# Last chunk of a state-space layer: the second norm from sums taken in pieces, weights on another queue, results in half passes

## What was changed

For the last chunk alone: SyncE no longer loads the weights of tiles 2 to 15; GpSimd issues them on its own queue after its last product. The tiles go through six PSUM banks in place of two. The transposes of e are counted in three pieces of 8, 5 and 3 tiles; by piece, ScalarE sums e*e and VectorE sums e*r, while later tiles are still computed, and TensorE sums e by matmuls of one column. From these three sums the mean and variance of `ff * e + r` follow in operations on 128 x 4 values, with reciprocals on VectorE in place of logarithm and exponential on ScalarE; no pass over the data is needed for them. The result is `c1 * e + (rq * r + nmr)` with c1 = ff * rq: ScalarE (tb 0, 2) and GpSimd (tb 1, 3) form the bracket in halves of 1024 columns, VectorE adds the rest, and each half is stored by itself. The steps at which SyncE transposes r and stores the last block of the chunk before move by a few.

```diff
+RT_LAST = (120, 121, 121, 123, 123, 125, 125, 127, 127, 127, 127, 127, 128,
            128, 129, 136)
...
+PIECES = ((0, 8), (8, 13), (13, 16))
...
+def rest_in(kt):
+    if kt < 2:
+        return "wr%d" % kt, 16
+    return "wp%d" % (kt % 4), (kt + 2) // 4 * 16
...
+            s.ps_late = lambda kt: (
+                pb[:, 512 + kt % 6 * 512:1024 + kt % 6 * 512] if kt % 6 < 2
+                else pa[:, (kt % 6 - 2) * 512:(kt % 6 - 1) * 512])
+            s.ps_se = pb[:, 0:NTB]
...
     def e_last(s, kt):
-        return s.g[:, kt % NG, kt // NG % 2, :]
+        if kt < 2 * NG:
+            return s.g[:, kt % NG, kt // NG, :]
+        return s.C_rep[:, kt % NG, kt // NG % 2, :]
...
-            if c == NCH and st == 0:
-                s.load_w_rest(e, 2)
-                s.load_w_rest(e, 3)
-            if c == NCH and st == S_FFN:
-                for kt in range(NKT):
-                    s.sync_et_last(e, kt)
-                    if kt + 4 < NKT:
-                        s.load_w_rest(e, kt + 4)
-            if r2_at(k, 6):
+            if r2_at(k, 6) and c < LAST:
                 s.sync_out(e, *r2_at(k, 6))
-        e.wait_ge(S["out_st"], NCH * NTB * 16)
+            if r2_at(k, 9) and c == LAST:
+                s.sync_out(e, *r2_at(k, 9))
+        for i in range(NDT):
+            if LAST * STEPS + RT_LAST[i] >= NK:
+                s.sync_rt(e, LAST, i)
+        for kt in range(NKT):
+            s.sync_et_last(e, kt)
+        for i in range(2 * NTB):
+            tb, half = divmod(i, 2)
+            row = LAST * TL + tb * 128
+            col = slice(half * DM // 2, (half + 1) * DM // 2)
+            e.wait_ge(S["o_ev_v"], i + 1)
+            e.dma_start(out=s.out_d[row:row + 128, col],
+                        in_=s.r2_late[tb][:, col]
+                        ).then_inc(S["out_st"], 16)
+        e.wait_ge(S["out_st"], (LAST * NTB + 2 * NTB) * 16)
...
     def sync_et_last(s, e, kt):
         S = s.sem
-        n = LAST * NKT + kt
         e.wait_ge(S["e_ev_v"], kt + 1)
         if kt == 0:
             e.wait_ge(S["sq"], LAST * NTB)
+        pc = next(q for q in range(NPC) if kt < PIECES[q][1])
         e.dma_start_transpose(
             out=s.eT[:, :, kt * 128:(kt + 1) * 128], in_=s.e_last(kt)
-        ).then_inc(S["et1" if n % 2 else "et0"], 16)
+        ).then_inc(S["el%d" % pc], 16)
 ...
         s.gpsimd_cmul(e, NK - 1)
+        for kt in range(2, NKT):
+            s.load_w_rest(e, kt)
+        for tb in (1, 3):
+            s.norm_r(e, tb, S["t_p"])
...
-    def vector_r2(s, e, tb):
-        S = s.sem
+    def norm_r(s, e, tb, done):
+        S = s.sem
         col = slice(tb, tb + 1)
-        if tb == 0:
-            e.wait_ge(row, n_row(LAST, "ff"))
-            e.wait_ge(S["out_st"], LAST * NTB * 16)
-        e.scalar_tensor_tensor(
-            s.r2(LAST, tb), s.eT[:, tb, :], t("ff")[:, col], s.rT[:, tb, :],
-            ALU.mult, ALU.add, accum_out=t("r2sum")[:, col]
-        ).then_inc(S["r2_t"], 1)
-        e.wait_ge(S["r2_t"], tb + 1)
-        e.tensor_scalar(t("nm")[:, col], t("r2sum")[:, col], -RD, None,
-                        ALU.mult).then_inc(row, 1)
-        s.token_mean(e, LAST, tb, row)
+        scale, bias = s.t("rq")[:, col], s.t("nmr")[:, col]
+        e.wait_ge(S["rt_in"], NJ * 16)
+        e.wait_ge(S["row_t"], n_last("nmr"))
+        for half in range(2):
+            cols = slice(half * DM // 2, (half + 1) * DM // 2)
+            out, r = s.r2_late[tb][:, cols], s.rT[:, tb, cols]
+            if tb % 2 == 0:
+                e.activation(out, r, AF.Identity, scale=scale, bias=bias
+                             ).then_inc(done, 1)
+            else:
+                e.tensor_scalar(out, r, scale, bias, ALU.mult, ALU.add
+                                ).then_inc(done, 1)
...
+        e.wait_ge(S["scan"], NK)
         for kt in range(2, NKT):
             s.ffn_rest(e, kt, PART[kt], NDT)
             s.ffn_mean(e, kt)
+        e.wait_ge(S["mrow_ev"], NCH)
+        for tb in range(NTB):
+            for kt in range(NKT):
+                if tb == 0:
+                    e.wait_ge(S["e_ev_v"], kt + 1)
+                mm = e.matmul(s.ps_se[:, tb:tb + 1],
+                              s.e_last(kt)[:, tb * 128:(tb + 1) * 128],
+                              s.avg_b[:, 0:1], start=(kt == 0),
+                              stop=(kt == NKT - 1), skip_group_check=True)
+        mm.then_inc(S["se_mm"], 1)
...
-            else:
-                e.wait_ge(S["e_ev_v"], kt - 1)
-            e.wait_ge(S["wr%d" % (kt % 4)], (kt // 4 + 1) * 16)
+            elif kt >= 6:
+                e.wait_ge(S["e_ev_v"], kt - 5)
...
+    def scalar_last(s, e):
+        S = s.sem
+        act = e.activation
+        t = s.t
+        for kt in range(NKT):
+            if LAST * STEPS + part_done(kt) >= NK:
+                s.scalar_part(e, kt)
+        s.scalar_r(e, NJ - 1)
+        s.scalar_mean(e, LAST)
+        s.scalar_mrow(e, LAST)
+        for tb in range(NTB):
+            s.scalar_srr(e, LAST, tb)
+        for pc, (first, end) in enumerate(PIECES):
+            e.wait_ge(S["el%d" % pc], (end - first) * 16)
+            for tb in range(NTB):
+                n = pc * NTB + tb
+                if pc == 0 and tb == 0:
+                    e.wait_ge(S["srr"], NCH * NTB)
+                if n >= 2:
+                    e.wait_ge(S["sq_l"], n - 1)
+                act(s.r2_b[:, tb % 2 * 1024:tb % 2 * 1024
+                           + (end - first) * 128],
+                    s.eT[:, tb, first * 128:end * 128], AF.Square,
+                    accum_out=s.acc[:, 0, tb, pc:pc + 1]
+                    ).then_inc(S["sq_l"], 1)
+        def after(name):
+            e.wait_ge(S["arow_l"], AROWS_LAST.index(name) + 1)
+        e.wait_ge(S["row_t"], n_last("v2"))
+        act(t("lv"), t("v2"), AF.Ln).then_inc(S["arow_l"], 1)
+        after("lv")
+        act(t("v"), t("lv"), AF.Exp, scale=0.5).then_inc(S["arow_l"], 1)
+        after("v")
+        act(t("w"), t("v"), AF.Exp, scale=-2.0).then_inc(S["arow_l"], 1)
+        e.wait_ge(S["row_t"], n_last("arg"))
+        act(t("lnq"), t("arg"), AF.Ln).then_inc(S["arow_l"], 1)
+        after("lnq")
+        act(t("rq"), t("lnq"), AF.Exp, scale=-0.5).then_inc(S["arow_l"], 1)
+        after("rq")
+        s.norm_r(e, 0, S["t_a"])
+        s.norm_r(e, 2, S["t_a"])
...
+    def vector_last(s, e):
+        S = s.sem
+        s.vector_mean(e, NCH)
+        for kt in range(NKT):
+            e.wait_ge(S["ffn_mm"], NCH * NKT + kt + 1)
+            e.wait_ge(S["part_ev"], kt + 1)
+            e.scalar_tensor_tensor(
+                s.e_last(kt), s.ps_late(kt), s.c_scl[:, kt:kt + 1],
+                s.part(kt), ALU.mult, ALU.add).then_inc(S["e_ev_v"], 1)
+            if kt == 9:
+                s.last_variance(e)
+            if kt >= 11 and kt < 15:
+                s.cross(e, 0, kt - 11)
+        for pc in (1, 2):
+            for tb in range(NTB):
+                s.cross(e, pc, tb)
+        s.last_scale(e)
+        s.last_norm(e)
+        for i in range(2 * NTB):
+            tb, half = divmod(i, 2)
+            cols = slice(half * DM // 2, (half + 1) * DM // 2)
+            e.wait_ge(S["t_p" if tb % 2 else "t_a"], tb // 2 * 2 + half + 1)
+            e.wait_ge(S["row_t"], n_last("c1"))
+            e.scalar_tensor_tensor(
+                s.r2_late[tb][:, cols], s.eT[:, tb, cols],
+                s.t("c1")[:, tb:tb + 1], s.r2_late[tb][:, cols],
+                ALU.mult, ALU.add).then_inc(S["o_ev_v"], 1)
+    def cross(s, e, pc, tb):
+        S = s.sem
+        first, end = PIECES[pc]
+        n = pc * NTB + tb
+        if tb == 0:
+            e.wait_ge(S["el%d" % pc], (end - first) * 16)
+            e.wait_ge(S["rt_in"], NJ * 16)
+        if n >= 2:
+            e.wait_ge(S["cr_l"], n - 1)
+        e.scalar_tensor_tensor(
+            s.junk_late[:, tb % 2 * 1024:tb % 2 * 1024 + (end - first) * 128],
+            s.eT[:, tb, first * 128:end * 128], 1.0,
+            s.rT[:, tb, first * 128:end * 128], ALU.mult, ALU.mult,
+            accum_out=s.acc[:, 1, tb, pc:pc + 1]).then_inc(S["cr_l"], 1)
...
-            if st == S_SEE[1][tb]:
-                if tb == 2:
-                    e.wait_ge(S["et0"], NCH * NKT // 2 * 16)
-                    e.wait_ge(S["et1"], NCH * NKT // 2 * 16)
-                else:
-                    e.wait_ge(S["see_v"], 1)
-                e.scalar_tensor_tensor(
-                    s.junk_late, s.eT[:, tb, :], 1.0, s.eT[:, tb, :],
-                    ALU.mult, ALU.mult, accum_out=t("see")[:, tb:tb + 1]
-                ).then_inc(S["see_v"], 1)
-        s.token_values(e, LAST, st, S["row_t"])
-        hit = r2_at(NK + st, 2)
-        if hit and hit[0] == LAST:
-            s.vector_r2(e, hit[1])
-        for tb in (2, 3):
-            if st == r2_step(LAST, tb) + 5:
-                col = slice(tb, tb + 1)
-                e.wait_ge(S["nmr"], n_a2(LAST, tb))
-                e.tensor_scalar(s.r2(LAST, tb), s.r2(LAST, tb),
```

(233 more changed lines are left out.)

34 lines of the change are left out of this document (14 added, 20 removed), and 2 rows, old and new, of the table names.

## What the kernel has to compute

```python
x_dbl = x @ x_proj_w.T                       # 128 ranks, B (16), C (16)
delta = softplus(x_dbl[..., :128] @ dt_proj_w.T + dt_proj_b)
state[t] = exp(delta[t] * A) * state[t-1] + delta[t] * B[t] * x[t]   # per channel and state
y = sum_n(state * C) + x * D_param
r = layernorm(x + y)                         # over 2048 channels
e = (r @ weight) * scale                     # ternary weight, 2048 x 2048
v = max(norm(e), 1e-7)
o = e * tanh(v) / (v + 1e-7)
o = o * min(0.99 / max(norm(o), 1e-7), 1)
out = layernorm(r + o)
```

## Where the time went without the edit

| | |
|---|---|
| time, median of 3 | 1292.1 us (1290.85 to 1292.7) |
| profiled execution | 1294.0 us |
| its span, the slowest core | 1292.4 us (cores 1279.4 to 1292.4) |
| busy share of the span | PE 73%, DVE 93%, ACT 77%, POOL 72% |

### Profiler output for the unedited kernel

The page is one execution under the profiler, slowest core; times in us unless marked ns, Lnnn a source line. Parts: engine busy times, 40 slices in busy tenths (PEclk is TensorE's granted clock), DMA queues, the critical chain, the costliest instruction groups (busy, mean ns, idle before and its releaser), DMA issues.

```text
span 1292.4 us, 27149 instructions; the slowest of 8 cores (1279.4 to 1292.4 us)
## 1 busy us (share of the span) xinstructions
PE 944.1 (73%) x8336; PEld 574.3 (44%) x8336; DVE 1195.9 (93%) x620; ACT 990.6 (77%) x1717; POOL 930.1 (72%) x622
## 2 busy tenths in 40 slices
PE   4466666676698996666688997776689997888750
PEld 1344444444454554444454554444445554444310
DVE  1999999999998999999998999999999999999544
ACT  1567677677776899899777698899877798999434
POOL 1976766768985667889996667788996666799400
PEclk9588888988898998888798999878799999999995
DMA  7487778753789774344869875335648774466853
GB/s 109 94 152 134 137 122 132 129 115 74 124 129 175 156 138 76 58 116 78 156 96 181 160 158 79 54 92 111 143 92 164 158 152 92 98 151 156 162 109 130
DMA packets 337084, 159.59 MB, mean 123 GB/s; under 512 B 311152, under 2 KB 321200, under 8 KB 334640
## 3 DMA queue, kind: packets, MB, share of 16 engines
q1 hardware_dynamic: 327696, 139.90, 55.5%
q0 software_dynamic: 9248, 17.96, 9.7%
HBM read 83.29 MB, written 25.23 MB: 84 GB/s over the span
## 4 chain that ended last, share of the span: by engine, by line
DVE 28%; issue 23%; ACT 22%; SPq 8%; POOL 7%; PE 5%; DMA 4%; ACTq 1%; DVEq 0%; POOLq 0%
DVE h L1352 26%; ACT dae_x L1069 11%; ACT dae_x L1067 5%; SPq L456 3%; POOL r_b L682 3%; DMA w_sl<-wbf 2%; POOL g L577 2%; SPq L411 2%; PE pb L902 1%; SPq L378 1%; PE pa L834 1%; DMA x_b<-xT 1%; SPq L389 1%; ACT delta L1056 1%; ACT delta L1050 1%
## 5 line engine op out<-in xcount | busy, mean ns | idle before, releaser
L1352 DVE TENSOR_TENSOR_SCAN h<-dae_x,state,pa 128x1024 bf16<-128x1024 f32 x384 | 862.1, 2320 | 19.5 <-PE pa L834 16.0
L577 POOL TENSOR_TENSOR g<-h,C_rep 128x1024 bf16<-128x1024 bf16 x320 | 678.1, 2127 | 236.6 <-DVE h L1352 225.9
L834 PE MATMUL pa<-diagB,uT 128*128 128x128 bf16 x4096 | 362.0, 234 | 242.9 <-DVE h L1352 226.4
L1067 ACT ACTIVATE dae_x<-delta,c_A 128x512 f32<-128x512 bf16 x512 | 367.2, 717 | 204.4 <-DVE h L1352 203.2
L834 PEld LDWEIGHTS pa<-diagB,uT 128*128 128x128 bf16 x4096 | 276.8, 104 | 434.8 <-issue 419.2
L1069 ACT ACTIVATE dae_x<-delta,c_A 128x511 f32<-128x511 bf16 x512 | 361.6, 706 | 0.0
L1352 DVE TENSOR_TENSOR_SCAN h<-dae_x,pa 128x1024 bf16<-128x1024 f32 x128 | 280.7, 2263 | 0.6
L902 PE MATMUL pb<-r_b,w_sl 128*128 128x512 bf16 x768 | 201.6, 385 | 14.8 <-DMA w_sl<-wbf 14.8
L794 PE MATMUL pb<-g,eye_b 128*128 128x512 bf16 x320 | 137.1, 428 | 13.8 <-ACT r_b L1106 10.1
L796 PE MATMUL pb<-g,eye_b 128*128 128x512 bf16 x320 | 135.7, 424 | 0.0
L813 PE MATMUL pb<-diagC,hT 128*128 128x128 bf16 x1536 | 130.1, 233 | 3.1 <-DMA hT<-h 3.0
(11 more groups left out here) (146 smaller groups left out, 734.8 us busy)
## 6 DMA issues: line engine op xcount, KB each, us to landing
w_sl<-wbf SPq DMA_DIRECT2D x64, 512.0 KB, 4.4
out<-r_b SPq DMA_DIRECT2D x13, 1024.0 KB, 4.3
x_b<-xT POOLq DMA_DIRECT2D x16, 512.0 KB, 8.9
wbf<-wsw POOLq DMA_DIRECT2D x16, 512.0 KB, 5.7
C_rep<-bcscr SPq DMA_DIRECT2D x20, 256.0 KB, 6.0
hT<-h SPq DMA_TRANSPOSE x192, 3.5
out<-diagB SPq DMA_DIRECT2D x2, 1024.0 KB, 5.4
uT<-u_b SPq DMA_TRANSPOSE x64, 3.1
```

What stands on the lines that cost most here:

```text
L577: e.tensor_tensor(s.g[:, g % NG, :, :], s.h[:, p, :, :], s.C_rep[:, GP.index(p), :, :], ALU.mult).then_inc(S["cmul"], 1)
L834: mm = e.matmul(s.ps_b[:, k % 2, n, tb * 128:(tb + 1) * 128], s.uT[:, j % 3, tb, :], s.diagB[:, p, tb, n, :], start=True, stop=True, skip_ ...
L1067: e.activation(s.dae_x[:, k % 3, 0, :], s.delta[:, j % 3, :], AF.Exp, scale=s.c_A[:, n:n + 1])
L1352: e.tensor_tensor_scan(s.h[:, p, :, :].rearrange("p n t -> p (n t)"), s.dae_x[:, k % 3, :, :].rearrange("p n t -> p (n t)"), s.ps_b[:, k % ...
```

## A guess before measuring

It took one chain after the last scan to set the end, with SyncE's queue and DMA engines 0.92 busy in the FFN. Savings of 7 + 14 = 21 us gave 1271 us, range 1265 to 1280.

## Measured

The kernel needs nearly the same time, 0.43% less.

The changed kernel takes 1285.25 us (median of 5 runs, 1284.07 to 1286.75), the kernel before 1290.85 us (5 runs): a ratio of 0.9957, 95% interval 0.9942 to 0.9971. That is 5.6 us faster; the forecast was 1271 us, some 20 us faster.

What follows compares the result with a forecast made beforehand.

Steps and rivals of the forecast that it cites:

- the forecast's first: Whole kernel: the change acts only after the last scan, where one chain sets the end.
- the tail: From the last scan to the end: 7 us less up to the last transpose of e, 14 after, 21 together.
- last piece's sums: After the last transpose of e lands: sums of the last piece take about 2.5 us; sums of e*e took 4.9 before.
- scale: After the last piece's sums: the scale takes 4.3 us, where it took 4.7 before.
- second norm's small operations: After the scale: small operations in steps near 0.27 us, 2.6 us together.
- first half of r: After the second norm's small operations: the first half of r takes 1.1 us.
- eight VectorE passes: Near the end: eight passes, each half of 2.37 us, 9.5 us together, overlapping the output's transfer.
- last pass, end: End of the kernel: about 4 us until the last half of the output lands.
- the FFN stage: Rest of the last chunk's FFN, 36.4 us before: last transpose of e lands at about 1247, 7 us earlier.
- The new queue: Last chunk's weights on GpSimd: about 0.6 us per tile off SyncE's queue, first two loads some 4 us earlier.
- the forecast's slower case: GpSimd loads take 14 us from released slot to landing: FFN 56 us, time about 1298 us; slower given 0.03.
- busy DMA engines: FFN after the last scan: DMA engines 0.92 busy, so the stage shortens by less than SyncE's queue is freed.

## Review

### Why the prediction was wrong

**The main cause: a store moved by three steps in the loop, which the forecast gave no price.** The step that failed is the forecast's first: that the change acts after the last scan. It went through the tail alone and put the moved steps of the loop at nothing. But the change also issues the third chunk's stores 9 steps after a block's first step in place of 6. It does so for all four blocks, not only for the last one, of which the description of the change speaks. The block buffer is single, and GpSimd's sum of the next block waits until the store has landed. Blocks begin 9 steps apart and the sum comes one step into a block, so four steps lay between a store and the next sum, and after the change one. On core 3, the slowest of the profiled execution, that left 4.4 us from the first store's issue until GpSimd was free for the sum, where it was 8.2 on that core before; the stores took 6.2 to 6.7 us to land. So GpSimd stood still three times, 2.40, 4.59 and 3.66 us on core 3 and 8.8 us in the mean of the cores, in the loop whose scans set the pace. The scans ended 8.9 us later.

With straight copies in place of the transposes, in both kernels of a pair, the late store alone made the kernel before 7.0 us slower (1273.24 to 1280.25 us), and putting it back made the changed kernel 6.0 us faster (1271.55 to 1265.58 us); the last scan moved by 5.9 and 5.5 us, and the tail by 1.5 and 0.4 us. That the store's step is the cause is shown both ways by these pairs. In the kernels with transposes the traces say the same: the scans keep within 0.9 us of the kernel before up to step 103 of the last chunk and then fall behind in three jumps, as many as there are waits. The changed kernel with its transposes and only the store put back was not measured. An estimate for it is 1285.25 less 6 to 9 us, 1276 to 1279 us.

**How the wait reaches the scan.** The chain of waits shows it: after the store lands, GpSimd sums for 4.06 us, ScalarE squares the sum, and the factors of the next scan stand behind that square in ScalarE's order. ScalarE's wait for the sum rose to 11.7 us on core 3, from 2.8 on that core before, and VectorE's idle time before scans, from 1088 us to the last scan, from 1.8 to 11.9 us; three of the five gaps after were ended by ScalarE's factors, the other two by TensorE's matmuls. This is why idle time on an engine that isn't the bottleneck did cost time here: what it makes is asked for in order by an engine that feeds the bottleneck.

**The moved transposes of r** are not needed to explain it. With copies and the store put back they stayed moved, and the last scan came back to 1198.8 us, against 1198.5 in the kernel before with copies. They were copies there, cheaper for SyncE's queue than transposes; but in the changed kernel itself the first of them was issued 4.3 us after the third store had landed, on every core, so they held up none of the three stores, and from step 122 on, while most of them were issued, the scans fell no further behind. What they did to the tail was not measured apart.

**The tail: right in kind, too large by 4 to 6 us.** The forecast was 21 us less; it won 14.9 in the mean of the cores (3.7 up to the last landing of e, where 7 was forecast, and 11.2 behind it, where 14 was), and 16.8 from one profiled slowest core to the other (81.4 to 64.6). Term by term on those cores, in us:

| from, to | forecast | measured |
|---|---|---|
| last scan, last e landed | 36.0 | 38.6 |
| last piece's sums | 2.5 | 2.4 |
| scale | 4.3 | 4.6 |
| second norm's small operations | 2.6 | 2.3 |
| first half of r | 1.1 | 1.4 |
| eight VectorE passes | 9.5 | 12.05 |
| last pass, end | 4.0 | 3.3 |

(Measured between 1217.90, 1256.49, 1258.90, 1263.46, 1265.74, 1267.18, 1279.23 and 1282.5.) The idea that sums taken beside the FFN replace four rows of sum, square and norm held: five of the seven terms are within 0.7 us. The forecast of the base was itself taken from the core with the second longest tail, 81.4 us, where the mean is 79.7.

Two terms were too small. The first is the eight passes, because VectorE and GpSimd slow each other: a half took GpSimd 1.19 us in its first two, which began ahead of VectorE's passes, and 3.19 in its other two, beside them; three of VectorE's passes took 2.05 to 2.11 us and five 1.27 to 1.28. With GpSimd's share given to ScalarE (in kernels with copies), every pass took 1.28 us and the eight 9.66, close to the 9.5 of the forecast. The median time fell by only 0.1 us, though (1265.07 to 1264.98). On the profiled slowest cores the transfer of the results took 14.57 and 14.35 us from the first store's issue to the last landing, and the wait from the last pass to the end grew from 5.0 to 6.3 us: more than half of the 2.4 us came back there. The Trainium skill's page "SBUF — State Buffer", section "Who interferes with whom", says that a VectorE instruction with two inputs in SBUF contends with a GpSimd instruction that reads SBUF; both are of that kind here, and the trace agrees with 1.27 against 2.05 us.

The second is the FFN stage, 38.6 us against 36.0. VectorE's last four evictions stand each behind a pass over e and r of 1.21 us, 4.8 us together, where the forecast allowed some 3; TensorE's last matmul ended at 1246.83 and the last eviction at 1252.74. And the last transpose of e took 3.64 us to land, 2.44 before. The new queue was as forecast: its first load was issued 2.3 us after the last scan against 7.0 before, and loads of 192 to 256 KB landed in 3.8 to 6.1 us, where the forecast's slower case needed 14. The forecast also said that busy DMA engines would keep the stage from shrinking as much as SyncE's queue was freed; a DMA share that rose from 0.72 to 0.82 over the stretch is in keeping with that, but no run tried it.

### What to carry to other kernels

Price every line of a diff that moves work inside the loop, even by a few steps: find who waits for what is moved, how long its transfer takes, and how many steps of slack there were. A store from a single buffer is a lock on that buffer until it lands; issue it as soon as the data is there. And split each core's span at the end of the loop before explaining a result: a gain in the tail and a loss in the loop cancel in the total, and only the split shows both.

### What the runs showed of the hardware

Where VectorE and GpSimd met in the last passes, GpSimd lost more: 1.19 us became 3.19 for its half, while VectorE's eight passes grew by a quarter, from 9.66 to 12.05 us. And a shorter stretch of passes need not end the kernel sooner: giving GpSimd's last passes to ScalarE took 2.4 us from VectorE's passes on all eight cores, 1.6 us from the mean span and 0.1 us from the median time, while the stores behind them took 14.57 and 14.35 us on the profiled slowest cores with the DMA engines 0.87 and 0.91 busy. A store of 1 MB landed in 6.2 to 6.7 us on core 3 when it was issued three steps later, and in 4.5 to 4.8 us at its old place on that core before; why it took longer stays open.
